# Moving the keys' decay to the values, the decay tables between x tiles, and a second staging of the q, k, v weights in place of a write-back

### Which function is being tuned?

```python
xn = layernorm(x)
q, k, v = (xn @ w.T split into 16 heads of 64 for w in (wq, wk, wv))
scores = (q @ k.T) * gamma[h] ** (i - j)      # causal, per head
y = scores @ v                                 # then normalized per head over all tokens
attn = (gn(y) * gn_w + gn_b) @ wo.T
ffn = (silu(xn @ wg.T) * (xn @ wu.T)) @ wd.T   # int32 weights / 127, hidden size 3072
out = x + attn + ffn
```

### Which lines change?

Gamma^-j is taken off the keys and put on the values: the table `vdec` holds one factor per token and head (128x16) in place of `kdec` (128x1024). VectorE now evicts v with that product, ScalarE evicts k by a plain copy; half of the first chunk's transposed x goes from ScalarE to VectorE. The layer-norm steps of the later chunks come earlier in a chunk. Of the tables, `vdec`, `mask` and `g128` go on GpSimd's queue between x tiles, `qdec` on the same queue ahead of the third weight unit, and the rest wait on SyncE's queue; each set has its own semaphore. The write-backs of the q, k, v units are taken out; instead GpSimd's queue casts the 12 units from their source into `s_w` once more, right behind the down units, and SyncE waits for them only ahead of sequence 1. With that, the third and later gate/up loads of chunk 0 wait for their ring buffers and their own staging, no longer for write-backs.

```diff
@@ -27,7 +27,17 @@
 X0_BEFORE_UNIT = {4: 4, 6: 5, 8: 6, 10: 7}
-X0_BEFORE_GU = {1: 8, 2: 9, 3: 10, 5: 11, 8: 12, 10: 13, 12: 14, 14: 15}
+X0_BEFORE_GU = {0: 8, 1: 9, 2: 10, 3: 11, 8: 12, 9: 13, 10: 14, 11: 15}
+def ln_steps(n, k):
+    if n == 0:
+        return {0: (0,), 1: (1,), 3: (2,), 5: (3,)}.get(k, ())
+    return {0: (0, 1), 1: (2, 3)}.get(k, ())
 def make_consts():
@@ -37,19 +47,19 @@
     qdec = np.zeros((128, NPAIR * 128), dtype=np.float32)
-    kdec = np.zeros((128, NPAIR * 128), dtype=np.float32)
+    vdec = np.zeros((128, H), dtype=np.float32)
     g128 = np.zeros((128, NPAIR), dtype=np.float32)
...
         qdec[rows, cols] = g[h] ** i
-        kdec[rows, cols] = g[h] ** (-i)
+        vdec[:, h] = g[h] ** (-i)
         g128[rows, h // 2] = g[h] ** 128
...
     epsb = np.full((128, 1), LN_EPS, dtype=np.float32)
-    return dict(qdec=qdec, kdec=kdec, g128=g128, mask=mask, avg=avg, ident=ident,
+    return dict(qdec=qdec, vdec=vdec, g128=g128, mask=mask, avg=avg, ident=ident,
                 epsb=epsb)
@@ -102,26 +112,26 @@
         for half in range(2):
-            put(("XT", 0, mt, half), 0, "a")
+            put(("XT", 0, mt, half), 0, "av"[half])
     for s in range(NSEQ):
...
             for i in value_order(n):
-                put(("V", n, i), 0, "a")
+                put(("V", n, i), 0, "v")
             for k in range(11):
...
                 elif c + 1 < NCH:
-                    put(("V", n + 1, 2 * k - 16), 0, "a")
+                    put(("V", n + 1, 2 * k - 16), 0, "v")
                 else:
...
                 if k < 8:
-                    put(("K", n, k), 0, "v")
+                    put(("K", n, k), 0, "a")
                 elif c + 1 < NCH:
-                    put(("V", n + 1, 2 * k - 15), 0, "a")
+                    put(("V", n + 1, 2 * k - 15), 0, "v")
                 else:
...
@@ -267,14 +278,9 @@
         def sync_program(e):
...
                 e.dma_start(out=t[:], in_=dram[nm]).then_inc(d_c0, 16)
-            e.wait_ge(d_first[0], 16)
-            for t, nm in ((qdec, "qdec"), (kdec, "kdec"), (mask, "mask"), (g128, "g128"),
-                          (gnw, "gnw"), (gnb, "gnb"), (avg, "avg")):
-                e.dma_start(out=t[:], in_=dram[nm]).then_inc(d_c1, 16)
-            e.wait_ge(d_gu[2], 64)
-            for a in range(NA):
-                e.wait_ge(d_first[a], 16)
-                e.dma_start(out=s_w[a], in_=ring[a][:]).then_inc(d_wb, 16)
+            e.wait_ge(d_first[3], 16)
+            for t, nm in ((gnw, "gnw"), (gnb, "gnb"), (avg, "avg")):
+                e.dma_start(out=t[:], in_=dram[nm]).then_inc(d_c2, 16)
             def released(u):
@@ -298,6 +304,8 @@
                 if s > 0:
+                    if s == 1:
+                        e.wait_ge(d_qkv, 16 * NA)
                     for a in range(NA):
@@ -305,8 +313,6 @@
                             e.wait_ge(d_gu[f // 4], 64)
-                        if n == 0 and f == 2:
-                            e.wait_ge(d_wb, 16 * NA)
                         load(unit_gu(n, f), NA + f)
@@ -341,11 +347,17 @@
                             ).then_inc(d_x0[t % 6], 16)
-            for t in range(4):
-                load_x0(t)
+            load_x0(0)
+            load_x0(1)
+            for t, nm in ((vdec, "vdec"), (mask, "mask"), (g128, "g128")):
+                e.dma_start(out=t[:], in_=dram[nm]).then_inc(d_c1, 16)
+            load_x0(2)
+            load_x0(3)
             for a in range(NA):
...
                     load_x0(X0_BEFORE_UNIT[a])
+                if a == 2:
+                    e.dma_start(out=qdec[:], in_=dram["qdec"]).then_inc(d_qdec, 16)
                 e.dma_start(out=ring[a][:], in_=dram["w_a"][a]).then_inc(d_first[a], 16)
@@ -356,6 +368,8 @@
                     e.dma_start(out=s_w[NA + NGU + f], in_=src).then_inc(d_dn[f // 4], 16)
+            for a in range(NA):
+                e.dma_start(out=s_w[a], in_=dram["w_a"][a]).then_inc(d_qkv, 16)
             for n in range(NSEQ * NCH - 1):
@@ -387,7 +401,10 @@
             def values(n, i):
...
                 out = bank_for(("V", n, i))
-                if ch == 0 and s == 0:
+                if ch == 0 and n == 0:
+                    e.wait_ge(a_ev, table[("XT", 0, mt, 0)].rank)
+                    e.wait_ge(v_ev, table[("XT", 0, mt, 1)].rank)
+                elif ch == 0 and s == 0:
                     e.wait_ge(a_ev, table[("XT", n, mt, 1)].rank)
...
@@ -435,7 +452,8 @@
                     e.wait_ge(v_o, 8 * n)
-                e.wait_ge(v_ev, table[("K", n, k)].rank)
+                e.wait_ge(a_ev, table[("K", n, k)].rank)
+                e.wait_ge(v_ev, table[("Q", n, k)].rank)
                 if gp > 0:
@@ -449,6 +467,8 @@
             def sums(n, k):
                 gp = 8 * n + k
+                if k == 0:
+                    e.wait_ge(v_ev, table[("V", n, 7)].rank)
                 if n < NCH:
...
@@ -634,12 +655,10 @@
                     four(pb[g.bank][:]), AF.Copy).then_inc(a_ev, 1)
-            def evict_v(n, i):
-                g = table[("V", n, i)]
-                mt, ch = i // 2, i % 2
+            def evict_k(n, k):
+                g = table[("K", n, k)]
                 e.wait_ge(p_grp, g.index + 1)
-                e.activation(vb[n % 2][:, 1024 * mt + 512 * ch:1024 * mt + 512 * (ch + 1)],
-                             pb[g.bank][:], AF.Copy).then_inc(a_ev, 1)
+                e.activation(ks[k % 3], pb[g.bank][:], AF.Copy).then_inc(a_ev, 1)
             def evict_t(n, k):
...
@@ -687,39 +706,34 @@
                     evict_x(0, t - 1, 0)
-                    evict_x(0, t - 1, 1)
             e.wait_ge(v_zero, 1)
...
                     more_x = s == 0 and c + 1 < NCH
-                    for i in value_order(n):
-                        evict_v(n, i)
                     for k in range(11):
-                        if s > 0 and 1 <= k <= 8:
-                            turn_k_by_dma(n, k - 1)
                         if k >= 4:
                             evict_y(n, k - 4)
-                        if n == 0 and k == 2:
-                            e.wait_ge(d_c1, 16 * 7)
+                        if n == 0 and k == 3:
+                            e.wait_ge(d_c1, 16 * 3)
                         if k >= 3:
                             state(n, k - 3)
-                        if k >= 8 and c + 1 < NCH:
-                            evict_v(n + 1, 2 * k - 16)
-                        elif k >= 8:
+                        if k >= 8 and c + 1 == NCH:
                             gate(NCH * s, k - 8)
...
                             evict_t(n, k - 1)
-                        if k >= 8 and c + 1 < NCH:
-                            evict_v(n + 1, 2 * k - 15)
+                        if more_x:
+                            for t in ln_steps(n, k - 1):
+                                normalize(4 * n + 4 + t)
+                        if k < 8:
+                            evict_k(n, k)
+                            if s > 0:
+                                turn_k_by_dma(n, k)
                         if more_x:
...
                                 evict_x(n + 1, (k - 2) // 2, k % 2)
-                            if k < 8:
-                                if k % 2 == 0:
-                                    root(4 * n + 4 + k // 2)
-                                else:
-                                    normalize(4 * n + 4 + k // 2)
+                            for t in ln_steps(n, k):
+                                root(4 * n + 4 + t)
                     evict_y(n, 7)
@@ -766,12 +780,26 @@
                              ).then_inc(v_ev, 1)
-            def evict_k(n, k):
-                g = table[("K", n, k)]
+            def evict_x(mt):
+                g = table[("XT", 0, mt, 1)]
                 e.wait_ge(p_grp, g.index + 1)
-                e.tensor_mul(four(ks[k % 3]), four(pb[g.bank][:]),
-                             each_of_four(kdec[:, 128 * k:128 * (k + 1)], 128),
-                             ).then_inc(v_ev, 1)
+                e.tensor_copy(
+                    xnT[:, 0:4096].rearrange("p (k t) -> p k t", k=8)[
+                        :, 4:8, 128 * mt:128 * (mt + 1)],
+                    four(pb[g.bank][:])).then_inc(v_ev, 1)
+            def evict_v(n, i):
+                g = table[("V", n, i)]
+                mt, ch = i // 2, i % 2
+                e.wait_ge(p_grp, g.index + 1)
+                o = 1024 * mt + 512 * ch
+                e.tensor_mul(
+                    vb[n % 2][:, o:o + 512].rearrange("p (h d) -> p h d", h=8),
+                    pb[g.bank][:].rearrange("p (h d) -> p h d", h=8),
+                    vdec[:, 8 * ch:8 * ch + 8].rearrange("p (h d) -> p h d", d=1).to_broadcast(
+                        [128, 8, 64])).then_inc(v_ev, 1)
             def advance(n, k, j):
...
@@ -879,31 +908,41 @@
                     ln_scale(t - 1)
-            e.wait_ge(d_c1, 16 * 7)
+                if t > 1:
+                    evict_x(t - 2)
+            evict_x(3)
```

(30 more changed lines are left out.)

### What did one profiled run look like?

How to read it: one execution, slowest core, us unless ns; L and a number is a source line. 1 busy time by engine, 2 the same in 40 slices (tenths; PEclk the granted TensorE clock), 3 DMA queues, 4 the chain that set the end, 5 groups by cost and what they waited for, 6 DMA issues and landing times.

```text
span 3151.7 us, 47601 instructions; the slowest of 8 cores (3134.6 to 3151.7 us)
## 1 busy us (share of the span) xinstructions
PE 3065.5 (97%) x17160; PEld 1427.5 (45%) x17160; DVE 1036.2 (33%) x2186; ACT 687.6 (22%) x1126; POOL 66.7 (2%) x132
## 2 busy tenths in 40 slices
PE   6986999999999999999999999999999999999999
PEld 3443444444444444444444444444444444444444
DVE  4654212122166521222226542222124662111121
ACT  4542212111123221111113231111122332010010
POOL 2200000000000000000000000000000000000000
PEclk9998999999999999999999999999999999999999
DMA  9999686776711666667551256685763135656562
GB/s 190 142 129 193 206 242 176 224 194 205 203 23 20 181 180 220 193 204 218 181 166 21 73 164 193 207 217 187 239 179 94 20 109 174 190 168 204 153 207 87
DMA packets 234736, 518.15 MB, mean 164 GB/s; under 512 B 118672, under 2 KB 118928, under 8 KB 233872
## 3 DMA queue, kind: packets, MB, share of 16 engines
q1 hardware_dynamic: 110736, 397.64, 40.8%
q0 software_dynamic: 13952, 67.12, 11.0%
q10 hardware_dynamic: 109824, 50.35, 8.1%
HBM read 477.28 MB, written 60.82 MB: 171 GB/s over the span
## 4 chain that ended last, share of the span: by engine, by line
PE 90%; issue 2%; DVE 2%; DMA 2%; ACTq 1%; ACT 1%; another core or an unknown queue 1%; SPq 0%; DVEq 0%; POOL 0%; POOLq 0%
PE pb L489 42%; PE pb L512 27%; PE pb L410 10%; PE pb L398 6%; ACTq L651 1%; ACT sb_Sb L662 1%; PE pb L532 1%; PE pb L444 1%; DMA sb_avg<-avg 1%; DVE sb_h L772 1%; PE pb L460 1%; PE pb L473 1%; PE pb L429 1%; DMA sb_h<-sb_h 1%
## 5 line engine op out<-in xcount | busy, mean ns | idle before, releaser
L489 PE MATMUL pb<-sb_xnT,sb_ring 128*128 128x512 bf16 x6144 | 1333.8, 379 | 19.4 <-DMA sb_ring<-s_w 19.4
L489 PEld LDWEIGHTS pb<-sb_xnT,sb_ring 128*128 128x128 bf16 x6144 | 600.4, 98 | 742.3 <-issue 22.0
L512 PE MATMUL pb<-sb_ring,sb_h 128*128 128x512 bf16 x2976 | 647.4, 379 | 0.0
L814 DVE SCALAR_TENSOR_TENSOR sb_h<-pb,sb_silu 128x512 bf16<-128x512 f32 x384 | 265.7, 692 | 1005.6 <-PE pb L489 968.9
L680 ACT ACTIVATE sb_silu<-pb 128x512 bf16<-128x512 f32 x384 | 229.7, 598 | 1169.1 <-PE pb L489 1168.7
L410 PE MATMUL pb<-sb_xnT,sb_ring 128*128 128x512 bf16 x2048 | 476.7, 386 | 3.6 <-issue 3.6
L512 PEld LDWEIGHTS pb<-sb_ring,sb_h 128*128 128x128 bf16 x2976 | 291.1, 98 | 351.3
L410 PEld LDWEIGHTS pb<-sb_xnT,sb_ring 128*128 128x128 bf16 x2048 | 193.8, 99 | 234.9 <-issue 19.5
L872 DVE TENSOR_TENSOR sb_xr<-pb,sb_xr 128x512 f32<-128x512 f32 x128 | 79.8, 684 | 509.7 <-PE pb L512 485.8
L398 PE MATMUL pb<-sb_ring,sb_xnT 128*128 128x512 bf16 x1024 | 234.6, 384 | 0.0
L512 PE MATMUL pb<-sb_ring,sb_yT 128*128 128x512 bf16 x992 | 219.2, 379 | 0.0
(11 more groups left out here) (64 smaller groups left out, 819.5 us busy)
## 6 DMA issues: line engine op xcount, KB each, us to landing
sb_ring<-s_w SPq DMA_DIRECT2D x676, 512.0 KB, 3.9
sb_xr<-x SPq DMA_DIRECT2D x64, 512.0 KB, 7.1
out<-sb_xr POOLq DMA_DIRECT2D x60, 512.0 KB, 7.1
sb_xl<-x ACTq DMA_DIRECT2D x48, 512.0 KB, 5.3
s_w<-w_gu POOLq DMA_DIRECT2D x24, 512.0 KB, 41.2
sb_ring<-w_a POOLq DMA_DIRECT2D x12, 512.0 KB, 32.6
s_w<-w_dn POOLq DMA_DIRECT2D x12, 512.0 KB, 111.1
s_w<-sb_ring SPq DMA_DIRECT2D x12, 512.0 KB, 127.0
```

Source lines behind the costliest of these rows:

```text
L489: mm = e.matmul(out[:], ring[u % R][:, o + 128 * kc:o + 128 * (kc + 1)], xn_tile(n, kc, 0, 512), start=kc == 0, stop=kc == 7)
L512: mm = e.matmul(pb[banks[mt]][:], rows[:, 128 * mt:128 * (mt + 1)], ring[u % R][:, 512 * (kk % 4):512 * (kk % 4 + 1)], start=kk == 0, stop ...
L814: e.scalar_tensor_tensor(h[:, 512 * fm:512 * (fm + 1)], pb[g.bank][:], INV127 * INV127, silu2[:, 512 * (fm % 2):512 * (fm % 2 + 1)], ALU.m ...
```

### How fast was the old version?

| | |
|---|---|
| time, median of 3 runs | 3151.24 us (3147.79 to 3162.61) |
| the profiled execution: time; span of its slowest core | 3153.2 us; 3151.7 us |
| spans of the 8 cores | 3134.6 to 3151.7 us |
| TensorE (PE) busy | 3065.5 us, 97% of the span |
| VectorE (DVE) busy | 1036.2 us, 33% |
| ScalarE (ACT) busy | 687.6 us, 22% |
| queue q1 (SyncE's loads) | 397.64 MB, 40.8% of the 16 DMA engines' span |
| queue q0 (GpSimd's casts, x tiles, outputs) | 67.12 MB, 11.0% |

### What was predicted before the run?

TensorE, busy 97% of the span, was taken as the bound, so only its idle stretches could be won. Losing 14 us in the first chunk and regaining some 5 us later gave about +9 us: 3160 us, range 3130 to 3177.

### Did it help?

The kernel now needs 0.93% more time.

The changed kernel took 3181.07 to 3187.11 us where the kernel before took 3147.79 to 3162.61 us: ratio 1.0093, 95% interval [1.0059, 1.0126], slower by about 30 us. The profiled execution took 3181.21 us; its cores span 3168.1 to 3179.7 us.

What follows compares the result with a forecast made beforehand.

Steps and rivals of the forecast that it cites:

- The main cause: Before the first feed-forward chunk: casting 12 units again costs 58 us of queue; meanwhile gate/up units come every 21.7 us.
- the sum of 9 us: Whole kernel: 14 us lost at the first chunk's gate/up units, some 5 us perhaps given back later, about +9 us.
- the first term: First chunk's feed-forward part: the eighth gate/up unit starts near 340 us instead of 326.1, so 14 us are lost.
- The queue's end: Casting queue, first feed-forward chunk: it drains about 48 us later, near 338 us, from about 290.
- How far the loads get meanwhile: Gate/up loads of the first chunk: ring buffers free perhaps at 220 us, some five more units land up to 338.
- The later sequences: After the first sequence: earlier key transposes in sequence 1 may give back some 5 us.
- The front's gain, swallowed: Start of the kernel: the 5.3 us table wait goes away, but waiting for gate/up loads swallows what the front gains.
- 13 us of early gaps: TensorE's early idle gaps: about 13 us won, beside 19.4 us before the first gate matmuls, if ring loads share fairly.
- The way to the other side: DMA queues, first chunk: ring loads get a fair share beside the casts, 3119 us; faster by over 0.5% had 0.22.
- The prediction's rival: DMA queues, first chunk: fair share for ring loads, TensorE keeps 19.4 and about 13 us, 3119 us; over 0.5% faster: 0.22.

### Why was the prediction wrong?

**The main cause was named, and two terms of the sum were off.** The change was forecast to end within 0.5%, at 3160 us with a range up to 3177, from 14 us lost in the first chunk's feed-forward part and 5 us gained in the later sequences. It took 3181 to 3187 us, 0.93% more than before. The last contraction started 31.0 us later than before: 21.2 us were lost up to the first chunk's contraction and 9.8 us after it. So of the 22 us by which the sum of 9 us fell short, 7 lie in the first term and 15 in the second, which had the wrong sign.

The main cause of the loss is the one that was named: casting the 12 q, k, v units again right behind the down weights keeps the casting queue busy until 338 to 341 us, and up to then the loads of gate/up weights get 22 GB/s. With the same casts moved behind the outputs of the first three chunks, the kernel took 0.9934 times the time before, and the contraction of the first chunk started at 352.9 us instead of 404.3. With the write-backs put back in place of these casts, it took 1.0015 times the time before, and that contraction started at 381.3 us.

**The queue's end: right, in part by luck.** The prediction said that the casting queue would drain near 338 us: from about 290 before, 48 us later. It drained at 337.8 to 340.8 us. But before the change it had drained at 280.7 to 284.1 us, so the delay was some 56 us. The start was set too late and the delay too small, and the two cancel. (The terms named, 58 us of casts and 8 us of ring loads less 16 us of write-backs, make 50 and not 48.)

**How far the loads get meanwhile: too small a loss.** The prediction counted five gate/up loads landed between 220 and 338 us, so that the eighth unit would start near 340 us, 14 us later than before. On the slowest core the buffers came free at 227.5 us, not 220; a load took 24 us, not 21.7; and by 338 us four had landed, the fifth at 341.2 us. The unit behind that fifth load ran in part at the lower clock level, 6.13 us where 3.56 is usual. The eighth unit started at 347.58 us, 21.3 us later than before; the mean of all cores is 21.2 us by the start of the contraction.

**The later sequences: the wrong sign. This is the step that failed.** The prediction gave them 5 us of gain from earlier key transposes. They lost 9.8 us in all. The waits for those transposes did not shrink (3.0 us before, 3.5 after, in the mean of the cores). What came up is a term that the sum did not have: with the values on VectorE, its program has two evictions of values ahead of the last update of the state, in the last three steps of a chunk, and such an eviction can wait for matmuls that TensorE has yet to make. TensorE's product for the state then waits for VectorE, 24.3 us in all instead of 9.2. With that update moved ahead of the evictions alone, these waits were 8.0 us, and the last contraction started 14.2 us earlier. The later sequences then took 4.5 us less than in the kernel before: a gain of about the size forecast was there under the loss, but not from the transposes (4.0 us of waits then), and what gives it stays open. The order was there to be read in the diff; the busy time of the engine does not show it (VectorE 33% in both).

**The front's gain, swallowed: right.** The first gate matmul of the changed kernel ran at 262.0 us instead of 293.6, 31.6 us earlier, and yet the contraction behind it started 21.2 us later: the waits for the next loads took it all. The prediction's 13 us of early gaps was too much in the mean: the last projection of the first sequence ended at 261.0 us instead of 269.0.

**The way to the other side.** The prediction's rival was that ring loads would get a fair share beside the casts, for 3119 us. They did not: from 227 to 335 us the casting queue sent 662 packets and SyncE's 642, but of 16.2 and 3.7 KB. The Trainium skill ("DMA: Bandwidth & Descriptors", section "Queues, rings and completion order") says that each DMA engine takes turns between its queues packet by packet; the counts here agree. Here the queues shared by packets, not by bytes. A time near the rival's came up only with both causes taken away: with the casts behind the outputs and the update of the state ahead of the evictions, the kernel took 3112 to 3118 us.

### What carries over to other kernels?

When staging is moved to another queue, ask what that queue holds back while it drains, and not only when its own data is needed. A queue with large packets can take most of the bytes from one with small packets (here 16.2 against 3.7 KB, and 22 GB/s were left for the small ones), and a transfer that nobody needs for some 500 us belongs behind the loads that are needed now. When an eviction is given to another engine, read that engine's program from the new instruction downwards: what stands behind it now waits for what the eviction waits for, however idle the engine is. A busy share shows neither.

### What did the runs show of the hardware that was not expected?

Bytes cost by where they stand. The 12 casts between the down weights and the first ring loads delayed the contraction of the first chunk by 51.4 us (404.3 against 352.9 us with the casts moved). That is nearly the 58 us that they take of the queue, by an estimate of 4.8 us for one unit (11.59 MB in 117 us at 90.4% of the engines). Behind the outputs, in lots of four that land in 18 to 31 us on the core shown, they cost no wait for ring loads: the 0.6 us of such waits that are left in the mean of four cores, and the 4.8 us in the kernel with both edits, all lie before 281 us, and the first lot is issued after 400 us. That the 14 ring buffers cover a lot of four is the likely reason; it was not tried with larger lots.
